# A four-layer graph network: 79 tiles of edge slots instead of 80

**Profiler page.** The page is one execution under the profiler, slowest core; times in us unless marked ns, Lnnn a source line. Parts: engine busy times, 40 slices in busy tenths (PEclk is TensorE's granted clock), DMA queues, the critical chain, the costliest instruction groups (busy, mean ns, idle before and its releaser), DMA issues. The chain is left out here.

```text
span 2756.8 us, 47795 instructions
## 1 busy us (share of the span) xinstructions
PE 2502.5 (91%) x13886; PEld 2133.7 (77%) x13886; DVE 2011.3 (73%) x5263; ACT 1396.0 (51%) x2911; POOL 1728.9 (63%) x1851
## 2 busy tenths in 40 slices
PE   3666399998999959999999889999999699999998
PEld 3444288887888859999999778888888588888886
DVE  7888666664666638888777768888888566666666
ACT  0766155555888845556555334333333255555554
POOL 0777255554777766777777468777777455555553
PEclk9999999999999979999999989999999899999999
DMA  8889533533455543343333144333333255555553
GB/s 252 242 247 240 178 91 113 151 123 114 140 161 165 179 143 109 116 131 110 114 116 113 65 134 131 121 112 114 110 116 109 93 148 154 153 151 151 153 152 115
DMA packets 146050, 388.14 MB, mean 141 GB/s; under 512 B 34371, under 2 KB 34691, under 8 KB 145314
## 3 DMA queue, kind: packets, MB, share of 16 engines
q0 software_dynamic: 101408, 304.38, 37.0%
q1 hardware_dynamic: 44498, 82.14, 10.1%
HBM read 261.83 MB, written 149.12 MB: 149 GB/s over the span
## 5 line engine op out<-in xcount | busy, mean ns | idle before, releaser
L1662 PE MATMUL c_pu<-c_Zhi,parts 128*128 128x256 f32 x640 | 182.1, 284 | 5.3 <-DVE c_Zlo L1580 5.3
L805 POOL DMA_INDIRECT f_Gsrc<-rows,indexS x80 | 76.9, 962 | 172.2 <-PE f_phsrc L2163 163.3
L2079 ACT ACTIVATE f_Mhi<-f_pm 128x512 fp32r<-128x512 f32 x80 | 47.8, 598 | 265.6 <-DVE f_pm L2112 258.9
L1664 PE MATMUL c_pu<-c_Zhi,parts 128*128 128x256 f32 x640 | 181.7, 284 | 0.0
L1663 PE MATMUL c_pu<-c_Zlo,parts 128*128 128x256 f32 x640 | 180.5, 282 | 0.0
L2103 DVE TENSOR_TENSOR f_Hlosrc<-f_phsrc,f_Hhisrc 128x512 fp32r<-128x512 f32 x80 | 55.3, 691 | 158.7 <-ACT f_Hhisrc L2073 158.7
L1821 ACT CAST d_Hhi<-d_ph 128x512 fp32r<-128x512 f32 x80 | 46.8, 584 | 230.1 <-PE d_ph L1942 230.0
L809 POOL DMA_INDIRECT h<-a_rows,indexD x80 | 80.4, 1005 | 120.1 <-ACT a_rows L1158 113.6
L1549 ACT ACTIVATE c_pu<-c_pu,c_b1col 128x256 f32<-128x256 f32 x160 | 61.6, 448 | 164.2 <-PE c_pu L1664 164.2
L784 PE MATMUL b_po<-parts,b_Thi 128*128 128x512 f32 x320 | 133.1, 416 | 2.3 <-ACT b_po L1150 2.1
L784 PE MATMUL a_po<-parts,a_Thi 128*128 128x512 f32 x320 | 132.7, 415 | 0.2
(11 more groups left out here) (461 smaller groups left out, 9611.2 us busy)
## 6 DMA issues: line engine op xcount, KB each, us to landing
rows<-r_xt SPq DMA_DIRECT2D x40, 520.0 KB
h<-q_zerorow SPq DMA_DIRECT2D x80, 256.0 KB
r_xt<-in_x SPq DMA_DIRECT2D x80, 256.0 KB, 4.9
a_wstage<-in_L_W SPq DMA_DIRECT2D x3, 1024.0 KB, 5.6
selrowsD<-selD SPq DMA_DIRECT2D x1, 2640.0 KB, 8.7
selrowsS<-selS SPq DMA_DIRECT2D x1, 2640.0 KB, 9.1
q_keyrowD<-in_dst POOLq DMA_DIRECT2D x1, 2560.0 KB, 17.1
q_keyrowS<-in_src POOLq DMA_DIRECT2D x1, 2560.0 KB, 30.9
```

The source lines that it names most:

```text
L805: return pool.indirect_dma_start(out, None, table, bass.IndirectOffsetOnAxis(ap=rows, axis=0))
L1662: pe.matmul(psum_u[:, o, :], g.Whi[2][:, c, cols], Zhi[:, c, :], start=c == 0, stop=False)
L1664: ins = pe.matmul(psum_u[:, o, :], g.Wlo[2][:, c, cols], Zhi[:, c, :], start=False, stop=c == C - 1)
L2079: nc.scalar.activation(Mhi[s][:, :], psum_m[s][:, :], ACT.Relu).then_inc(s_Mhi, 1)
```

**Old kernel.**

| what | value |
|---|---|
| time, median of 3 runs | 2760.44 us (2759.67 to 2761.7) |
| the profiled execution: time, span | 2758.56 us, 2756.8 us |
| TensorE matmul busy | 2502.5 us, 91% |
| VectorE busy | 2011.3 us, 73% |
| ScalarE busy | 1396.0 us, 51% |
| GpSimd busy | 1728.9 us, 63% |
| TensorE's mean granted clock | 0.982 |

**Reference program.**

```python
h = relu(layernorm(x)); x = x + gnn0(h)   # twice: relu(segment_sum((h @ W.T + b)[src], dst))
h = relu(layernorm(x)); x = x + gnn1(h)   # h = (1+eps)*h + segment_sum(h[dst], src); relu(h@W1.T+b1)@W2.T+b2; LayerNorm
h = relu(layernorm(x)); x = x + gnn2(h)   # neigh = mean over edges of h[dst]@Wn.T+bn; LayerNorm(h + relu(h@Ws.T+bs+neigh))
h = relu(layernorm(x)); x = x + gnn3(h)   # segment_sum(relu(concat(h[src], h[dst]) @ W.T + b), src)
```

**Modification.** The loop of the ranks handles edges for ET = 79 tiles (10,000 edges need 78.125) while x keeps its 80; everything behind it, up to the last layer, uses 79 tiles. The rows that pad x are cleared by four transfers of 120 rows instead of two of 128. Numbers of groups are rounded up, waits count the uses of each ring place, and LayerNorm's last group in layers 1 and 2 is one tile. The core of the diff:

```diff
+def uses(tiles, ring, s):
+    return len(range(s, tiles, ring))
...
+    ET = -(-NODES // P)
+    EN = ET * P
...
-                for rows, n in zip(g.xs, (1, P, P)):
-                    sp.dma_start(rows[N + 1 - n:N + 1, :], zero_row[0:n, :]).then_inc(q_end, 16)
+                half = (N - NODES) // 2
+                sp.dma_start(g.xs[0][N:N + 1, :], zero_row[0:1, :]).then_inc(q_end, 16)
+                for rows in g.xs[1:3]:
+                    for row in (NODES + 1, NODES + 1 + half):
+                        sp.dma_start(rows[row:row + half, :], zero_row[0:half, :]).then_inc(q_end, 16)
...
-                        at(i, u, 1, RX, NT, before)
-                        at(i, u, 0, RX, NT, pick)
+                        at(i, u, 1, RX, ET, before)
+                        at(i, u, 0, RX, ET, pick)
                         at(i, u, 0, RX, NT, statistics_x)
                         at(i, u, 0, RX, NT, aggregate_x)
...
-                        at(i, u, -1, U, NT, move)
+                        at(i, u, -1, U, ET, move)
...
+        g.NT = ET
+        g.keycol, g.same, g.cont = ({k: of[k][:, 0:ET] for k in KEYS} for of in (g.keycol, g.keylast, g.keyprev))
+        g.index = {k: g.index[k][:, 0:ET, :] for k in KEYS}
+        g.selrows = {k: g.selrows[k][:, 0:ET, :] for k in KEYS}
...
-                    sp.dma_start(record[k][:, :, :], g.sorted[k][P:N + P, :].rearrange("(t j) q -> t j q", j=P))\
+                    sp.dma_start(record[k][:, :, :], g.sorted[k][P:EN + P, :].rearrange("(t j) q -> t j q", j=P))\
...
+    def size(self, T):
+        return self.part(T)[1] if self.in_last(T) else self.group
...
-        g.qrow16 = g.hold2.enter_context(nc.sbuf_tensor("qrow16", [NT, N], I16))
+        g.qrow16 = g.hold2.enter_context(nc.sbuf_tensor("qrow16", [NT, NT * P], I16))
...
-        LAST = ((NT - 8, 4), (NT - 4, 2), (NT - 2, 2))
+        EARLY = NT // QUAD * QUAD
+        LAST = ((EARLY, 4), (EARLY + 4, 2), (EARLY + 6, NT - EARLY - 6))
...
-    GR = NT // U
-    PAIRS = NT // 2
+    GR = -(-NT // U)
+    PAIRS = -(-NT // 2)
+    LAST = ((NT - 1, 1),)
...
-        ln_y, ln_x = Norm(e, "lny", False), Norm(e, "lnx", True)
+        ln_y, ln_x = Norm(e, "lny", False, 2, LAST), Norm(e, "lnx", True, 2, LAST)
...
-                ln_y.make_scales(pool, T, neg_half, ylen[:, s:s + 2])
+                ln_y.make_scales(pool, T, neg_half, ylen[:, s:s + ln_y.size(T)])
...
-                pe.wait_ge(s_Zlo, 2 * T.t + 2)
+                pe.wait_ge(s_Zlo, NT if isinstance(T.t, int) and T.t == PAIRS - 1 else 2 * T.t + 2)
```

More of the change, by code:

```diff
@@ L125, in prepare_orders @@
     KEYS = ("D", "S")
-    g.same, g.cont = g.keylast, g.keyprev
-    g.ownerc, g.unused, g.ownerdram = g.lastc, g.minus_prev, g.lastdram
+    ET = -(-NODES // P)
+    EN = ET * P
     g.sorted = {k: nc.dram_tensor("edges" + k, [N + 3 * P, 4], F32, kind="Internal").ap() for k in KEYS}
@@ L134, in prepare_orders @@
     held = Env(nc, g.hold, "h_")
-    g.empty, g.free = g.listed, held.sb("free", [NT, P], F32)
+    g.free = held.sb("free", [NT, P], F32)
     g.before_f, g.ones_f = held.sb("beforef", [P, P], F32), held.sb("onesf", [P, P], F32)
-    before_f, ones_f, empty, free = g.before_f, g.ones_f, g.empty, g.free
+    before_f, ones_f = g.before_f, g.ones_f
     with ExitStack() as ctx:
@@ L333, in _ @@
                 for k in KEYS:
-                    for row in (P - 1, N + P):
+                    for row in (P - 1, EN + P):
                         sp.dma_start(g.sorted[k][row:row + 1, 0:1], sentinel[:, :]).then_inc(q_end, 16)
-                for rows, n in zip(g.xs, (1, P, P)):
-                    sp.dma_start(rows[N + 1 - n:N + 1, :], zero_row[0:n, :]).then_inc(q_end, 16)
+                half = (N - NODES) // 2
[3 more added lines that the diff above has]
+                        sp.dma_start(rows[row:row + half, :], zero_row[0:half, :]).then_inc(q_end, 16)
                 def load(T):
@@ L365, in _ @@
                 sp.wait_ge(q_zero, 16 * NT)
-                sp.wait_ge(q_end, 16 * 7)
+                sp.wait_ge(q_end, 16 * 9)
             @block.vector
@@ L439, in _ @@
                     for s in range(R):
-                        pool.wait_ge(q_moved[k][s], 16 * (NT // R))
+                        pool.wait_ge(q_moved[k][s], 16 * uses(ET, R, s))
             @block.scalar
@@ L477, in body @@
                     for u in range(U):
-                        at(i, u, 0, U, NT, table_of)
-                        at(i, u, 1, U, NT, hot)
-                        at(i, u, 0, U, NT, name_ends)
+                        at(i, u, 0, U, ET, table_of)
+                        at(i, u, 1, U, ET, hot)
+                        at(i, u, 0, U, ET, name_ends)
                         if u % 2 == 0:
@@ L510, in body @@
                     for u in range(U):
-                        at(i, u, 0, U, NT, look)
+                        at(i, u, 0, U, ET, look)
                 straight(GR, 0, 0, body)
         c12.close()
[L516 to L538, removed]
+        g.NT = ET
+        g.keycol, g.same, g.cont = ({k: of[k][:, 0:ET] for k in KEYS} for of in (g.keycol, g.keylast, g.keyprev))
+        g.index = {k: g.index[k][:, 0:ET, :] for k in KEYS}
+        g.selrows = {k: g.selrows[k][:, 0:ET, :] for k in KEYS}
+        g.seldram = {k: g.seldram[k][0:ET, :] for k in KEYS}
@@ new lines, in prepare_orders @@
+        g.rank_hi, g.rank_lo = ({n: of[n][:, 0:ET] for n in "zq"} for of in (g.rank_hi, g.rank_lo))
+        g.degcol, g.rdeg, g.ownerc, g.unused, g.minus_key, g.minus_q, g.node_f = (
+            column[:, 0:ET] for column in (g.degcol, g.rdeg, g.lastc, g.minus_prev, g.minus_key, g.minus_q, g.node_f))
+        g.ownerdram, g.qdram = g.lastdram[:, 0:ET, :], g.qdram[0:ET, :]
+        g.listed, g.free = g.listed[0:ET, :], g.free[0:ET, :]
+        g.empty = g.listed
+        empty, free = g.empty, g.free
@@ new lines, in prepare_orders @@
+        scol = {k: sb("scol" + k, [P, 3, ET], F32) for k in KEYS}
+        record = {k: sb("record" + k, [ET, P, 4], F32) for k in KEYS}
+        rowT = {k: sb("rowT" + k, [ET, P + 2], F32) for k in KEYS}
+        owner = {k: sb("owner" + k, [ET, P], F32) for k in KEYS}
+        opens = {k: sb("opens" + k, [ET, 1], F32) for k in KEYS}
+        ownerc = {"D": sb("ownercD", [P, ET], F32), "S": g.ownerc}
+        selrow = {k: sb("selrow" + k, [ET, SEL], I16) for k in KEYS}
+        alike = {k: sb("alike" + k, [ET, P + 1], F32) for k in KEYS}
@@ new lines, in prepare_orders @@
+        front, back, length = ({k: sb(n + k, [ET, P], F32) for k in KEYS} for n in ("front", "back", "length"))
+        tips = {k: sb("tips" + k, [ET, 4], F32) for k in KEYS}
+        tiprow = {k: sb("tiprow" + k, [1, 4, ET], F32) for k in KEYS}
+        reach = {k: sb("reach" + k, [1, 2, ET + 1], F32) for k in KEYS}
+        reachc = {k: sb("reachc" + k, [ET, 2], F32) for k in KEYS}
+        tmp_t = sb("tmpt", [ET, P], F32)
+        tmp_c = sb("tmpc", [P, ET], F32)
+        tmp_c2 = sb("tmpc2", [P, ET], F32)
@@ L577, in _ @@
                     step(dve.tensor_tensor(alike[k][:, :], rowT[k][:, 1:P + 2], rowT[k][:, 0:P + 1], ALU.is_equal))
-                    ones = ones_f[0:NT, :]
+                    ones = ones_f[0:ET, :]
                     step(dve.tensor_tensor_scan(front[k][:, :], alike[k][:, 0:P], ones, 0.0, ALU.mult, ALU.add))
@@ L596, in _ @@
                     dve.wait_ge(o_pe, 4 + 2 * m)
-                    step(dve.tensor_copy(tiprow[k][:, :, :].rearrange("p q t -> p (q t)"), ptips[0:1, 0:4 * NT]), "read" + k)
-                    step(dve.tensor_tensor_scan(reach[k][:, 0, 1:NT + 1], tiprow[k][:, 1, :], tiprow[k][:, 0, :], 0.0,
+                    step(dve.tensor_copy(tiprow[k][:, :, :].rearrange("p q t -> p (q t)"), ptips[0:1, 0:4 * ET]), "read" + k)
+                    step(dve.tensor_tensor_scan(reach[k][:, 0, 1:ET + 1], tiprow[k][:, 1, :], tiprow[k][:, 0, :], 0.0,
                                                 ALU.mult, ALU.add))
-                    step(dve.tensor_tensor_scan(reach[k][:, 1, NT - 1::-1], tiprow[k][:, 3, ::-1], tiprow[k][:, 2, ::-1],
+                    step(dve.tensor_tensor_scan(reach[k][:, 1, ET - 1::-1], tiprow[k][:, 3, ::-1], tiprow[k][:, 2, ::-1],
                                                 0.0, ALU.mult, ALU.add), "reach" + k)
@@ L604, in _ @@
                     dve.wait_ge(o_pe, m + 1)
-                    step(dve.tensor_copy(scol[k][:, 0:2, :], ptr[k][:, 0:2 * NT]))
+                    step(dve.tensor_copy(scol[k][:, 0:2, :], ptr[k][:, 0:2 * ET]))
                 for m, k in enumerate(KEYS):
                     dve.wait_ge(o_pe, 7 + m)
-                    step(dve.tensor_copy(reachc[k][:, :], prank[0:NT, 400:402]))
-                    step(dve.tensor_tensor_scan(front[k][:, :], alike[k][:, 0:P], ones_f[0:NT, :], reachc[k][:, 0:1],
+                    step(dve.tensor_copy(reachc[k][:, :], prank[0:ET, 400:402]))
```

(48 more changed lines are left out.)

**Forecast.** The prediction took TensorE to set the pace in the four layers, with VectorE deciding layer 1's end. Gains of 21.9 + 6 + 3 + 1 + 1.5 = 33 us, less about 1.5 us kept back, gave 2729 us, range 2722 to 2737 us.

**Effect.**

| kernel | median us | lowest to highest | ratio to before, 95% interval |
|---|---|---|---|
| before | 2760.44 | 2759.67 to 2761.7 | |
| changed | 2787.37 | 2787.02 to 2789.55 | 1.01 [1.0086, 1.0114] |

The changed kernel is 27 us slower. Its profiled execution has a span of 2787.8 us (before 2756.8), so the traces are 31.0 us apart. TensorE was busy for 2489.3 us (before 2502.5) at a mean granted clock of 0.977 (before 0.982): less busy time, and more time without work (298.5 us against 254.3).

A forecast was written before the change was run, and what follows sets the result against it.

The forecast's parts named there:

- I keep about 1.5 us back for the odd number of tiles (transfers over 79 partitions, ...): Allowance against the gain, about 1.5 us, for transfers over 79 partitions and extra row clearing in front of the loads.
- strongest way to a slower kernel: Behind the loop of the ranks, 79-row transfers split badly over DMA engines; stretch 35 to 70 us, kernel 2764 us; slower 0.02.
- TensorE's pace: Both layer 0 passes, layers 2 and 3: TensorE bounds; one tile less saves 3.9, 4.0, 7.1, 6.9 us, 21.9 us together.
- The ends of the passes: Less work after the last products: layer 1 saves 6 us, layer 2 about 3, layer 0's second pass about 1.
- The loop of the ranks: Still handles all 80 tiles of x; one tile's edge work less, against added row clearing, saves 1.5 us.

**Why the prediction was wrong.**

The forecast was 2729 us, 31 us less than before; measured were 2787.37 us, 27 us more. The cause is that transfers whose outer count was 80 now count 79, and such a transfer runs on one DMA engine instead of all 16. With the one load of the row of node places put back to 80 partitions the kernel took 2753.63 us; with the small transfers of the orders cut into 64 and 15 as well, 2738.18 us. In the other direction, the kernel before with that load cut into 79 and 1 partitions took 2796.86 us instead of 2760.77. The single engine is read from the changed kernel's trace: over 70 us the load filled 5.5% of the time of 16 engines, 0.88 of one, and the loads of the orders never passed 27 GB/s, where they had reached 364 GB/s before.

**The step that failed: "I keep about 1.5 us back for the odd number of tiles (transfers over 79 partitions, ...)".** That term measured 49 us: 33.7 us with the one load repaired, 15.5 us more with the orders. The forecast did name this mechanism as its strongest way to a slower kernel, but only for the orders, where it counted 35 us more and the first fetch of layer 0 came 17.4 us later, and it gave a slower kernel a chance of 0.02. It missed the other place altogether: it does not count the load of the row of node places. That load looks like background, because nobody needs it before the second pass. Its 1.6 MB were indeed not waited for. But while it sat on one DMA engine for some 70 us, the gathers that the first pass did wait for took 22.5 us (median) to land instead of 3.5 us. The Trainium skill's page "DMA: Bandwidth & Descriptors", section "Queues, rings and completion order", says that a DMA engine takes turns between the queues that have work for it, a packet at a time. That would explain why a gather with a share on the busy engine waits there; the runs show the delay of the gathers, not the turns. The packet counts of 530 to 600 us fit it: the load moved 79 packets of 20 KB, and the gathers and stores moved 1,428, some 89 for each of 16 engines (an estimate, as if spread evenly), so on the busy engine there was about one of the load's for each of theirs. No run changed the size of the load's packets.

**TensorE's pace: right for three passes, 1.8 us too small for the first.** The forecast took one tile's TensorE work off each pass but layer 1's: 3.9, 4.0, 7.1 and 6.9 us. Layer 3, from its first fetch to the end, took 571.4 us instead of 577.9, 6.5 us less. Layer 2's part up to the end of the last product shrank by 7.0 us. In layer 0's second pass the time from the first edge sum to the last shrank by 4.0 us. Layer 0's first pass, once the load went to 80 partitions, took 320.3 us between the first fetches instead of 326.0, 5.7 us less where one tile is 3.9; why it gained more is open. The view that the passes are bound by TensorE stood.

**The ends of the passes: counted too large.** Layer 0's second pass, layer 1 and layer 2 became 3.3, 2.9 and 4.0 us shorter, where with their ends 5, 6 and 10 us were counted. The forecast took a single tile in LayerNorm's last group for half of a pair's work. In layer 1 the end, from the last split of the hidden rows (start 1565.45 before, 1609.71 after) to the first fetch of layer 2, shrank from 25.8 to 23.1 us, not by 5. In layer 2 the last product is followed by more time than before: from the end of TensorE's last instruction to layer 3's first fetch 18.2 us instead of 15.3. The timeline of VectorE in the changed kernel there:

```profile
2198.22 0.70 DVE L1900 SCALAR_TENSOR_TENSOR d_po<-d_po,d_H 128x512 f32<-128x512 f32 x1 [0.90 <-PE d_po L808]
...
2202.91 0.75 DVE L1912 SCALAR_TENSOR_TENSOR d_po<-d_po,d_lnymv,d_gamma 128x512 f32<-128x512 f32 x1
2207.81 0.75 DVE L1921 SCALAR_TENSOR_TENSOR d_rows<-d_po,d_ylen,d_X 128x512 f32<-128x512 f32 x1 [4.14 <-issue]
```

and that of GpSimd:

```profile
2204.78 1.04 POOL L831 DMA_INDIRECT rows<-d_rows,indexS  x1 [0.79 <-POOL d_rows L905]
2206.12 0.98 POOL L831 DMA_INDIRECT rows<-d_rows,indexS  x1 [0.30 <-issue]
2207.11 0.60 POOL L898 TENSOR_TENSOR d_ylen<-d_lnyvar,d_neghalf 128x1 f32<-128x1 f32 x1
```

The single tile's scale `d_ylen` stands in GpSimd's order behind the two stores of the pair before, and VectorE is idle for 4.14 us until it comes. Layer 1 has the same wait with 2.29 us. At the end of the kernel before, where the last group is a pair, VectorE is idle for 0.60 us before the same step in layer 2 and for 0.38 us in layer 1. A pair's two tiles share one such round through GpSimd; a single tile needs a round of its own, right behind the pair's. This is read from the traces; no run with another order of these steps was made.

**The loop of the ranks: a gain of 1.5 us was counted, none came.** The first load of the orders is issued at 291.12 us, before at 290.58 us. The tiles of x kept their number. Why the edge work of one tile less saved nothing there is open.

Adding up the spans with both repairs in place: +2.7 up to the first fetch of layer 0, then -5.6, -3.2, -2.5, -3.2 and -6.3 us for the five passes, -18.1 us in all, which is 2738.7 against 2756.8 us. So with both repairs 18 us were to be had (22.6 us by the medians, 2760.77 to 2738.18) rather than the 33 us that the forecast added up. Part of the rest is the price of the cut in the orders: twelve loads take 7.1 us to issue, the six undivided ones before took 2.7 us.

**What to carry to other kernels.**

When a tile count changes, list each transfer whose outer dimension is that count, before counting the arithmetic saved, and look at its divisors: a row more, unused, was worth 34 us here. A load that nobody waits for is not free if it occupies a single DMA engine, because the transfers that are waited for very likely have a share on that engine too (here they landed after 22.5 us instead of 3.5 us). And a last group of one tile does not cost half of a pair at the end of a pipeline, since the round trip between engines stays whole (in layer 2 the end grew by 2.9 us; read from the traces).

**What was not expected of the hardware.**

- The 79-row transfer itself is issued quickly (0.24 us); it is the next issue on the queue that takes long, 3.91 us for a load of the records in the changed kernel, and 5.76 us for a single row of 20 KB behind the 79 rows of 20 KB where the kernel before had its load cut into 79 and 1. What holds these issues no run shows.
- One transfer at 25 to 27 GB/s, while the DMA engines were on average busy for 0.20 to 0.23 of the time, more than halved TensorE's rate of work for 60 of the some 73 us that it was under way. The mean share of the DMA engines gave no hint of a bottleneck; the floor in the GB/s line between the bursts, and the landing times of the gathers, did.
- The granted clock fell in that stretch too, to 0.83, 0.87 and 0.76, with TensorE busy for 12 to 14 of each 20 us. It was back at 0.95 and then 1.00 in the next two windows, where TensorE was busy for all of the 20 us.
